# Weight preparation inside the local attention's program, text loaded at its head, and output products in larger groups, in an early-fusion kernel

**Profiler page.** How to read it: one execution, slowest core, us unless ns; L and a number is a source line. 1 busy time by engine, 2 the same in 40 slices (tenths; PEclk the granted TensorE clock), 3 DMA queues, 4 the chain that set the end, 5 groups by cost and what they waited for, 6 DMA issues and landing times. The chain is left out here.

```text
span 1571.2 us, 42205 instructions
## 1 busy us (share of the span) xinstructions
PE 1444.0 (92%) x14511; PEld 1318.9 (84%) x14511; DVE 1185.3 (75%) x2605; ACT 1067.1 (68%) x5759; POOL 762.1 (49%) x699
## 2 busy tenths in 40 slices
PE   2799999999999999999998349998999999969999
PEld 2799999999999999999997248988888888845555
DVE  2389999999889999999999678754566767764554
ACT  2988888888888888888882046653666666644554
POOL 1478778787878777787875331101700010021111
PEclk9999999999999999999999669999999999979999
DMA  4322222222222222222400240041100000003333
GB/s 155 108 82 82 85 93 93 84 81 82 82 82 82 81 85 89 97 83 82 120 2 1 61 101 3 3 163 30 28 28 28 2 28 29 28 28 74 86 85 77
DMA packets 93058, 106.55 MB, mean 68 GB/s; under 512 B 79682, under 2 KB 82754, under 8 KB 83778
## 3 DMA queue, kind: packets, MB, share of 16 engines
q1 hardware_dynamic: 92290, 99.89, 20.8%
q10 hardware_dynamic: 576, 4.19, 0.7%
HBM read 85.20 MB, written 18.87 MB: 66 GB/s over the span
## 5 line engine op out<-in xcount | busy, mean ns | idle before, releaser
L409 ACT ACTIVATE x_bank<-x_bank 128x64 f32<-128x64 f32 x2048 | 430.3, 275 | 32.1 <-PE x_bank L479 31.9
L409 ACT ACTIVATION_READ_ACCUMULATOR x_bank<-x_bank 128x1 f32 x2048 | 403.1, 226 | 0.0
L363 POOL TENSOR_TENSOR wv<-wv 128x1024 f32<-128x1024 f32 (+2 forms) x192 | 279.8, 1457 | 174.2 <-DVE wv L642 164.2
L514 PE MATMUL v_bank<-w_v,pixel 128*128 128x128 f32 x2048 | 295.4, 288 | 7.3 <-DVE wv L642 7.2
L479 PE MATMUL x_bank<-centre,pixel 128*128 128x128 f32 x2048 | 289.4, 286 | 11.7 <-ACT x_bank L409 8.8
L479 PEld LDWEIGHTS x_bank<-centre,pixel 128*128 128x128 f32 x2048 | 266.8, 200 | 14.0 <-issue 10.9
L514 PEld LDWEIGHTS v_bank<-w_v,pixel 128*128 128x128 f32 x2048 | 263.5, 198 | 13.4 <-DVE wv L642 9.0
L507 PE MATMUL k_bank<-w_k,pixel 128*128 128x128 f32 x2048 | 272.8, 282 | 2.1 <-DVE kq L605 2.1
L507 PEld LDWEIGHTS k_bank<-w_k,pixel 128*128 128x128 f32 x2048 | 256.5, 197 | 2.4 <-DVE kq L605 2.4
L642 DVE TENSOR_TENSOR wv<-v_bank,weight 128x512 f32<-128x512 f32 x256 | 174.5, 682 | 58.1 <-PE v_bank L514 55.2
L397 ACT ACTIVATE pixel<-x_half 128x256 f32<-128x256 f32 x512 | 206.7, 482 | 0.0
(11 more groups left out here) (181 smaller groups left out, 2477.2 us busy)
## 6 DMA issues: line engine op xcount, KB each, us to landing
x_half<-in_x SPq DMA_DIRECT2D x60, 1024.0 KB, 5.1
h_scratch<-tokens_buffer SPq DMA_DIRECT2D x3, 2048.0 KB, 20.4
tokens_buffer<-h_scratch SPq DMA_DIRECT2D x1, 6144.0 KB, 18.9
h_scratch<-tokens_buffer SPq DMA_DIRECT2D x6, 1024.0 KB, 4.5
res<-h_scratch SPq DMA_DIRECT2D x64, 96.0 KB, 2.1
out<-final SPq DMA_DIRECT2D x64, 96.0 KB, 1.8
x_half<-in_x ACTq DMA_DIRECT2D x4, 1024.0 KB, 6.2
qkvg<-in_L_attn_Wq SPq DMA_DIRECT2D x2, 64.0 KB, 4.0
```

What stands on the lines that cost most here:

```text
L363: pool.tensor_tensor(s[:, 0:m], s[:, 0:m], s[:, m:2 * m], ALU.add).then_inc(agg_part, 1)
L409: last = act.activation(bank[:, j, img], bank[:, j, img], ACT.Square, accum_out=squares[slot % 2][:, group, img:img + 1])
L514: last = pe.matmul(v_bank[:, j, :], patches(slot, half, i, j), k.w_v[:], start=True, stop=True)
```

**Timings so far.**

| what | value |
|---|---|
| time before, median of 3 (lowest to highest) | 1573.88 us (1573.14 to 1574.33) |
| the profiled execution: its time, its span | 1573.9 us, 1571.2 us |
| mean granted clock of PE | 0.968 of full speed |
| busy: PE, DVE, ACT, POOL | 92%, 75%, 68%, 49% of the span |
| the last step of weight preparation on DVE begins | 28.40 us |
| ACT's first pixel work (L397) begins | 30.15 us |
| DVE's first variance step for pair 0 (L585) begins | 52.61 us |
| PE busy from 100 to 300 us | 200.00 of 200 us |
| PE busy from 1200 to 1290 us (tied output) | 90.00 of 90 us; DVE 62.47, ACT 59.11 |
| PE busy from 1450 to 1571 us (feed-forward) | 117.47 of 121 us; DVE 63.91, ACT 58.64 |

**Task.**

```python
# tok: 4x4 patches; 16x16 = 256 tokens an image, 16 pixels a token, 8 heads
q  = _ln(reduce_feats, ln_q_w, ln_q_b) @ Wq.T
kv = _ln(unf, ln_kv_w, ln_kv_b) @ Wkv.T
attn = softmax(einsum('bhpd,bhpnd->bhpn', q * scale, k), axis=-1)
h = reduce_feats + einsum('bhpn,bhpnd->bhpd', attn, v) @ proj_w.T + proj_b
h = concatenate([h, txt], axis=1)                      # (64, 384, 64)
# attn: one attention matrix for each head between the 64 rows, tied over the 384 positions
mn = layernorm(layernorm(h)) * gamma + beta
att = softmax(einsum('slhc,tlhc->sth', q, k) * scale, axis=1)
h = h + (einsum('sth,tlhc->slhc', att, v) * sigmoid(mn @ Wg + bg)) @ Wo + bo
# ffn: each row is routed to one of 16 experts, two expert layers
z = relu(layernorm(h) @ Wi.T + bi)
for l in range(2):
    z = relu(z @ Ws[l].T + bs[l] + z @ Wr[l, e].T + br[l, e] + z)
out = h + z @ Wo.T + bo
```

**Patch.**

- `setup_weights` becomes a class whose parts are called inside `local_attention`'s own block, so there is no meeting of the engines between them. Its small tiles lie in the `wv` buffers, its two PSUM banks are `k_bank`. PE does step -2 (centring of the first half) before the weight transposes, then waits until the weights are moved, then goes on with step -1.
- SP issues the 24 small loads, then pair 1, then the text, and then its loop of further pairs. DVE waits for the text behind the weight preparation, measures 12 of the 32 text groups ahead of steps -2 and -1 and 20 behind them; none are left for the last step.
- `tied_output`: the output product is made once a chunk (one group of 64 instructions) instead of once a quarter (16); `gatedT` gets eight buffers instead of two.
- `feed_forward`: the last layer, the residual, the load and the store handle two rows at a time.

```diff
@@ local_attention, sync
+                setup.loads(sp)
+                load_half(sp, x, k, 1, 1, 0)
+                load_half(sp, x, k, 1, 1, 1)
+                sp.dma_start(k.h_tok[:, :, 2, :], w["txt"].rearrange("b t c -> t b c")).then_inc(text_loaded, 16)
                 over_pairs(body)
-                sp.dma_start(k.h_tok[:, :, 2, :], w["txt"].rearrange("b t c -> t b c")).then_inc(text_loaded, 16)
@@ gpsimd
+                setup.constants(pool)
@@ scalar
+                load_half(act, x, k, 0, 0, 0)
+                load_half(act, x, k, 0, 0, 1)
@@ affine_means
+                    if r == 0:
+                        act.wait_ge(setup.loaded, 16 * setup.LOADS)
@@ tensor
-                over_pairs(body)
+                pe.wait_ge(setup.vec, 3)
+                body(-2, -2 % RING)
+                setup.turn(pe)
+                pe.wait_ge(setup.weights_moved, 8)
+                over_pairs(body, -1)
@@ vector
-                        if r == PAIRS:
-                            dve.wait_ge(text_loaded, 16)
-                            for n in range(16 * half, 16 * half + 16):
-                                measure_text(n)
-                over_pairs(body)
+                setup.prepare(dve)
+                dve.wait_ge(text_loaded, 16)
+                for r in range(12):
+                    measure_text(r)
+                body(-2, -2 % RING)
+                body(-1, -1 % RING)
+                for r in range(12, PAIRS):
+                    measure_text(r)
+                over_pairs(body, 0)
@@ tied_output, tensor
-                def output(n, a):
-                    pe.wait_ge(moved, 4 * n + a + 1)
-                    if a == 0:
-                        wait(pe, added, n)
-                    for i in range(2):
+                def output(n, par):
+
+                    pe.wait_ge(moved, 4 * n + 4)
+                    wait(pe, added, n)
+                    for i in range(CH):
                         for half in range(2):
                             for side in (slice(0, 64), slice(64, 128)):
-                                last = pe.matmul(r_bank[side, 2 * a + i], gatedT[a % 2][:, 2 * i + half, side], k.attn_wo[:, half],
+                                last = pe.matmul(r_bank[side, i], gatedT[par][i // 2][:, 2 * (i % 2) + half, side], k.attn_wo[:, half],
                                                  start=(half == 0), stop=(half == 1))
                     last.then_inc(out_mm, 1)
...
                         if a == 0 and inside(n - 3):
-                            output(n - 3, 3)
-                        if a > 0 and inside(n - 2):
-                            output(n - 2, a - 1)
+                            output(n - 3, 1 - par)
@@ feed_forward, tensor
+                def last_layer(b, slot):
+
+                    pe.wait_ge(relu[2], b + 2)
+                    wait(pe, final_ready, b - 2)
+                    for row in range(2):
                         for j in range(3):
                             for side in range(2):
-                                last = pe.matmul(dst[64 * side:64 * side + 64, 64 * j:64 * j + 64],
-                                                 hid[2][par][:, P * j + 64 * side:P * j + 64 * side + 64], k.ffn_wo[:],
+                                last = pe.matmul(bank[3][slot // 2][64 * side:64 * side + 64, 192 * row + 64 * j:192 * row + 64 * j + 64],
+                                                 hid[2][slot + row][:, P * j + 64 * side:P * j + 64 * side + 64], k.ffn_wo[:],
                                                  start=True, stop=True)
-                    last.then_inc(mm[n], 1)
+                    last.then_inc(mm[3], 2)
 
                 def body(b, slot):
-                    for n in (3, 2, 1, 0):
+                    if slot % 2 == 0 and inside(b - 4):
+                        last_layer(b - 4, slot)
+                    for n in (2, 1, 0):
                         if inside(b - n):
                             layer(n, b - n, (slot - n) % RING)
@@ feed_forward, scalar
-                    wait(act, mm[n + 1], b - 1)
+                    wait(act, mm[n + 1], b - 1 if n == 0 else b - 3)
@@ feed_forward, vector, finish
-                    dve.tensor_tensor(final[slot][:], bank[3][slot % 2][:, 0:192].rearrange("p (j c) -> p j c", j=3),
-                                      res[slot][:], ALU.add).then_inc(final_ready, 1)
+                    dve.tensor_tensor(final[pair][:], bank[3][pair][:, 0:384].rearrange("p (j c) -> p j c", j=6),
+                                      res[pair][:], ALU.add).then_inc(final_ready, 2)
```

More of the change, by code:

```diff
@@ L79, in load_half, with __init__ @@
     eng.dma_start(k.x_half[slot][half][:], pair[:, half]).then_inc(k.x_loaded[slot][half], 16)
-def setup_weights(nc, x, w, k):
-    with ExitStack() as stack:
-        t = Memory(nc, stack)
+class SetupWeights:
+    LOADS, STEPS = 24, 21
+    def __init__(self, x, w, k, t, scratch, banks):
         C = 64
[L88 to L222, removed]
-                last.then_inc(moved, 1)
-                dve.wait_ge(product, 6)
-                dve.tensor_scalar(wi_s[:], bank[1][:, 0:128], 64.0, None, ALU.mult).then_inc(moved, 1)
-                dve.wait_ge(moved, 6)
-                step(dve.tensor_copy(k.wi_hi[:], wi_s[:]))
-                step(dve.tensor_tensor(k.wi_lo[:], wi_s[:], k.wi_hi[:], ALU.subtract))
-                copy(6, k.ffn_wo[:], bank[0][:, 0:64])
-                copy(7, k.expert_bias[:], bank[1][:, 0:32])
-            @block.tensor
-            def _(pe):
-                pe.wait_ge(made, 2)
-                pe.wait_ge(vec, steps[0] - 2)
-                n = [0]
-                def start():
-                    if n[0] >= 2:
-                        pe.wait_ge(moved, n[0] - 1)
-                    n[0] += 1
-                    return bank[(n[0] - 1) % 2]
-                pe.transpose(start()[:, 0:128], wkv2[:].rearrange("p a b -> p (a b)"), k.ident[:]).then_inc(product, 1)
-                for src in (wq2, proj2, proj2):
-                    pe.transpose(start()[:, 0:64], src[:].rearrange("p a b -> p (a b)"),
-                                 k.ident[0:64, 0:64]).then_inc(product, 1)
-                b = start()
-                pe.wait_ge(moved, 4)
-                pe.matmul(b[:, 0:64], vbias_cols[:], projT[:], start=True, stop=True).then_inc(product, 1)
-                pe.transpose(start()[:, 0:128], wi[:].rearrange("p a b -> p (a b)"), k.ident[:]).then_inc(product, 1)
-                pe.transpose(start()[:, 0:64], wo_nat[:], k.ident[0:64, 0:64]).then_inc(product, 1)
-                pe.transpose(start()[:, 0:32], brs[:], k.ident[0:32, 0:32]).then_inc(product, 1)
@@ new lines, in __init__, with part @@
+        self.x, self.w, self.k, self.bank = x, w, k, banks
+        flat = scratch[1][:].rearrange("p n c -> p (n c)")
+        used = [0]
+        def part(rows, columns):
+            used[0] += columns
+            return flat[0:rows, used[0] - columns:used[0]]
+        self.qkvg, self.qkvg_s = (scratch[0][:].rearrange("p n c -> p (n c)")[:, 1024 * i:1024 * i + 1024] for i in range(2))
+        self.qkvg = self.qkvg.rearrange("p (n c) -> p n c", n=4)
+        self.wkv, self.wv, self.kvw_row, self.kvb_row = part(P, C), part(C, C), part(P, C), part(C, C)
@@ new lines, in __init__ @@
+        self.wq2, self.proj2 = (part(C, 2 * C).rearrange("p (d c) -> p d c", d=2) for _ in range(2))
+        self.wkv2, self.wi = (part(P, 2 * C).rearrange("p (d c) -> p d c", d=2) for _ in range(2))
+        self.wkv_sum, self.vbias = part(P, 1), part(C, 1)
+        self.wvb, self.projT, self.projb_row = part(C, C), part(C, C), part(P, C)
+        self.ones, self.vbias_cols, self.brs, self.bss = part(C, P), part(C, P), part(32, P), part(32, P)
+        self.wi_s, self.wo_nat = part(P, P), part(C, P)
@@ new lines, in __init__, with loads, load @@
+        self.loaded, self.zeroed, self.made = t.sem("loaded"), t.sem("zeroed"), t.sem("made")
+        self.vec, self.product, self.weights_moved = t.sem("vec"), t.sem("product"), t.sem("weights_moved")
+    def loads(self, sp):
+        C = 64
+        def load(dst, src):
+            sp.dma_start(dst, src).then_inc(self.loaded, 16)
+        load(self.wkv[:], self.w["tok_Wkv"])
+        load(self.wv[:], self.w["tok_Wkv"][C:2 * C, :])
+        load(self.wq2[:], spread(self.w["tok_Wq"], 1, 2))
+        load(self.proj2[:], spread(self.w["tok_proj_w"], 1, 2))
+        load(self.wi[:], spread(self.w["ffn_Wi"], 1, 2))
+        for d in range(2):
+            load(self.k.lnq_w[d * C:(d + 1) * C, :], self.w["tok_ln_q_w"].unsqueeze(1))
+            load(self.k.lnq_b[d * C:(d + 1) * C, :], self.w["tok_ln_q_b"].unsqueeze(1))
+            for n, name in enumerate(("attn_Wq", "attn_Wk", "attn_Wv", "attn_Wg")):
+                load(self.qkvg[d * C:(d + 1) * C, n, :], self.w[name])
+        load(self.kvw_row[:], self.w["tok_ln_kv_w"].partition_broadcast(P))
+        load(self.kvb_row[:], self.w["tok_ln_kv_b"].partition_broadcast(C))
```

(174 more changed lines are left out.)

4 lines of the change are left out of this document (1 added, 3 removed).

**Predicted.** The prediction took the time to be set by the head, where attention waits for the weights, and two stretches in which PE never pauses. Its terms, -11 - 3 - 11 - 5 = -30 us, gave 1544 us, range 1535 to 1556.

**Outcome.** The kernel now needs 1.5% less time.

The changed kernel took 1549.34 us (median of 4, 1548.82 to 1550.39), the kernel before 1573.51 us beside it: a ratio of 0.9848, 95% interval 0.9831 to 0.9865, or -24.2 us. The prediction was 1544 us, range 1535 to 1556.

The account below looks back on a forecast made before the run.

Parts of the forecast that it names:

- The head, forecast -14 us: Local attention: PE's second lead-in step moves from 40.4 to 28.7 us, about -11 us; last 16 text statistics go, -3 us.
- The text just in time: Head: text issued near 17 us, landing near 24, takes 14.1 us, 12 statistics 2.4 more: ready about 40.5 us.
- The feared case: Head: late text holds root steps and loads 15 us; with PE waits in 24 chunks, about 1580 us; slower 0.03.
- The tied output, forecast -11 us: Tied output: each chunk loses three groups at about 0.17 us, 24 x 3 x 0.17 = -12 us; -11 with new waits.
- The 1 us of new waits: Tied output: a few new waits on the copies by ACT reduce the gain from -12 to -11 us.
- The feed-forward, forecast -5 us: Feed-forward, where PE never pauses: 32 groups fewer save 5.5 us, about 0.5 given back at its end.
- two thirds of both stretches: The two stretches where PE never pauses: DVE and ACT busy only two thirds, so the slower case is held unlikely.
- 0.5 us was to be given back: End of the feed-forward: two rows finished and stored together cost about 0.5 us of the 5.5 us gain.

**Why the total came out near the forecast although two of its terms did not.**

The main cause of the outcome, -24.2 us: the output product of the tied attention in one group a chunk, which alone took 20.0 us off, and the earlier start of the local attention with the text at its head, which alone took 14.0 us off; pairing the rows of the feed-forward gave 10.5 us back. The forecast was -30 us.

**The head, forecast -14 us: right in size.** The step was that PE's second lead-in step (step -1, the centring of pixels behind the weights) would follow the last weight step at 28.7 us instead of beginning at 40.4, and that 3 us of text statistics would leave the end. The head's change alone measured -14.0 us. In the trace PE began that step at 30.25 us: the weight chain on DVE itself ended 1.6 us later than before (its last step began at 30.01 instead of 28.40). The first score came 10.2 us earlier, not 11, and the statistics took 2.9 us from the end. Most of the delay lies in the chain itself. From the start of its first step to the start of its last it took 11.0 us in each of the four traces that keep the old weight preparation, and 12.0 to 12.5 in the four that have the new one. In all four of these some of the first DVE steps are stretched while POOL works on the pixels of a pair, which it did not do at that time before. In the changed kernel it is the first, 1.10 us long instead of 0.22: it runs from 17.88 to 18.98 us, POOL's sums over pixels (f<-f) from 17.64 to 19.70. In the reordered kernel told of below the first step has its old length, 0.23 us, and the fourth and fifth together take 1.50 us instead of 0.55, and end at 19.64 us, where the same work on POOL ends at 19.59. That POOL is the cause is not shown: no run moved its work away. The start of the chain, when the last small load is there, was 0.5 us later in the changed kernel, but it lies between 17.1 and 18.0 us in the old traces and between 17.2 and 17.9 in the new ones, so this part is no effect of the change that can be told from chance.

**The text just in time: too cautious.** The text was expected to start when pair 1 had landed and to be there near 38 us. It was there 15.9 us after its issue at 17.50, and DVE began its statistics at 33.47 us, and had 5.89 us of idle time behind the first 12 of them before the first variance step was due. The feared case, in which the text holds up DVE's variance steps (and the loads queued behind it) for 15 us, did not come.

**The tied output, forecast -11 us: the mechanism was right and the size little more than half.** The step was that a group of 64-column instructions costs about 0.17 us besides its instructions, 72 times. That figure was read from the distance between the start of a group and the start of what follows it, which holds only what the group costs on its way out. From start to start 12 instructions take 0.50 us, 16 take 0.61, 24 take 0.85 and 64 take 2.01: 0.029 us an instruction and 0.15 us on the way out. But the same boundary also costs ahead of the group and behind it:

| part of one group's cost, us | with a group | without | difference |
|---|---|---|---|
| gate projections, start to the next start | 0.53 | 0.43 to 0.44 | 0.09 |
| the group's own exit | | | 0.15 |
| the transpositions behind it | 0.49 | 0.43 to 0.44 | 0.06 |

Together 0.30 us. The chunk went from 12.25 to 11.35 us, which is 3 x 0.30. With 72 groups that is 21.6 us; the stretch lost 20.6 and the kernel with only this part 20.0. The 1 us of new waits that had been allowed for did not come, and the group of 64 made PE wait nowhere in the chunk. With eight buffers and the groups left as they were the kernel took 1572.24 us against 1572.78: the gain is not that of copies on ACT that no longer wait. Why a boundary costs this is open: the 64-column instructions write one half of the partitions at a time (`side`), the instructions around them all of them, and no run here separates that from the number of columns.

The Trainium skill, in "TensorE: Matmul & The Clock Gate", section "Back-to-back issue gap", gives about 60 cycles, an issue floor near 25 ns, as the isolated gap of a matmul of up to 64 columns. Inside a group here the instructions stood 29 ns apart, near that figure, though with a weight load before each; the transpositions beside them, of 128 columns, stood 0.11 us apart. That the floor sets the 29 ns is shown by no run.

**The feed-forward, forecast -5 us: wrong, the other way.** The step was that PE never pauses there, so that 32 groups fewer are 32 times 0.17 us less. That read the stretch by PE's busy share, and took the idle time of DVE and ACT as slack. They were said to be busy for two thirds of both stretches; in this one it was half (63.91 and 58.64 of 121 us). They had slack in throughput, but not in latency. Alone, this part made the kernel 10.5 us slower. PE takes the layers of different rows in a fixed order. The second and the third layer are expert layers, and the third reads the second's result after a relu on DVE. Between these two of a row stood the first layer of another row (0.32 us) and the last layer of a third (0.50 us for 12 instructions). DVE needs 0.62 us for that relu, and 0.72 us pass from its start to the start of the layer that reads it. While 0.8 us of other work lay between, PE did not wait. With the last layer in every second iteration only, every other iteration has just 0.32 us there, and the third layer began 0.76 us after the last matmul of the first layer, where 0.16 us is the distance without a wait (read in the reordered kernel below): 0.60 us lost. The group that was left out saved about 0.15 us on the way out and 0.10 on the way in (0.26 instead of 0.16 us stand between the first layer's last matmul and a group), 0.25 a pair. So 4.62 - 0.25 + 0.60 = 4.97 us; measured were 4.95 a pair. That is 0.33 us more than before, and 10.6 us for the 32 pairs. The end of the stretch, where 0.5 us was to be given back, gave back 1.1: from the start of the last output group to the end of the span it is 4.45 us instead of 3.35.

Two runs show that it is this distance. With the last layer on PE again in each iteration, but the doubled residual steps and the 192 KB transfers kept, a row took 2.31 us again (every fourth one 2.37) and the kernel 1538.85 us, against 1549.34. With all instructions of the pairing kept and only their order changed, so that a whole iteration of other layers stands between a row's second layer and its third, the pair took 4.57 us and the kernel 1537.65 us. There 0.2 us a pair went to a new wait for ACT: in every other iteration only the third layer of another row (0.7 us) stands between a row's first layer and its second, and once PE no longer waited for DVE, that did not cover ACT's relu (0.58 us) and the way to it and back.

The gap in the trace of the changed kernel carried the words "issue" and, for the weight load, ACT. Neither was the cause: ACT's relu at that place ended at 1467.46 us, behind the start of the expert layers at 1467.28, and DVE's ended at 1467.18.

The Trainium skill says in "Perfetto Trace Analysis", section "Optimizing Scalar/DVE Operations", that where Scalar or Vector are not saturated but make bubbles on other engines, breaking up instructions may let the work be done sooner. This trace bears out the first half: DVE was idle for 0.76 us before the very relu that PE waited for. Breaking that relu up was not tried.

**The sum.** The tied output gained 9 us more than forecast and the feed-forward lost 15.5 us against its forecast; the difference, 6.5 us, is nearly the whole miss of 5.8 (the three parts, measured alone, add up to -23.5 us). That the time fell within the range was in good part luck: a term that was too small by nearly half and one with the wrong sign made up for each other.

**What to carry to other kernels.**

Where an engine is busy all the time, ask of each instruction to be moved not only what it costs, but which latency of another engine it covers: count, for each pair of dependent instructions on that engine, the other work between them, in both halves of an alternating loop, and compare it with the relu or copy in the middle. Merging small groups is worth the entry, the exit and what follows; read it from a whole period with and without a group, not from one distance between starts. If grouping takes the filler away, change the order before giving the grouping up.

**What was not expected of the hardware.**

The boundary of a group of fp32 matmuls with 64 columns cost TensorE 0.30 us at a granted clock of 1.00: 0.09 ahead, 0.15 behind, and 0.06 in the four transpositions that follow, though these work on other data and wait for nothing the profile shows. In the feed-forward, where f16 matmuls with 384 columns stand ahead of it and fp32 matmuls with 384 columns behind, it was about 0.25 us.

In the head, small DVE steps took about 1 us longer while POOL worked on other tiles, in all four traces where the two fall together; the cause is not shown.

A pause of 1.42 us on PE marked "issue" in the tied scores of the kernel before had no counterpart after. One of 1.41 to 1.48 us stands in three of the four traces with the old weight preparation and in none of the four with the new one; no run here shows what it was.
